# The last stage of an attention and expert kernel: bias rows, norm, output and mask loads put in another order

**Trace summary.** One profiled execution on the slowest core, in us unless ns is written; L12 is line 12 of the kernel. 1 busy time (PEld: TensorE's weight loads), 2 busy tenths in 40 slices (PEclk: granted clock), 3 DMA queues, 4 the chain that ended last, 5 costly groups with the idle time before them and its releaser, 6 DMA issues. The chain is left out here.

```text
span 3339.4 us, 68142 instructions
## 1 busy us (share of the span) xinstructions
PE 3276.8 (98%) x20848; PEld 1702.4 (51%) x20848; DVE 2899.4 (87%) x2990; ACT 2510.6 (75%) x5655; POOL 946.2 (28%) x1403
## 2 busy tenths in 40 slices
PE   7999999999999999999999999999999999899998
PEld 6444444444444444444444444444444444588887
DVE  7758999999999999999999999999999999477776
ACT  3557888888888888888888888888888888643443
POOL 2550222222222222222222222222222222244443
PEclk9999999999999999999999999999999999999999
DMA  6783333333333333333333233333333333355553
GB/s 195 206 237 52 55 55 57 58 58 57 57 57 55 60 58 57 57 56 57 55 55 55 55 55 55 55 55 55 55 55 55 55 55 65 113 167 162 158 154 120
DMA packets 139828, 271.66 MB, mean 81 GB/s; under 512 B 30128, under 2 KB 75248, under 8 KB 127280
## 3 DMA queue, kind: packets, MB, share of 16 engines
q1 hardware_dynamic: 137456, 266.71, 37.8%
q10 hardware_dynamic: 2112, 1.35, 0.2%
HBM read 173.59 MB, written 84.93 MB: 77 GB/s over the span
## 5 line engine op out<-in xcount | busy, mean ns | idle before, releaser
L946 DVE TENSOR_REDUCE half_max<-m_ps 128x1 f32<-128x1024 f32 x2006 | 2366.8, 1220 | 197.3 <-PE m_ps L873 192.7
L840 ACT ACTIVATE prob<-s_ps 128x512 f32<-128x512 f32 (+1 forms) x5120 | 2187.5, 522 | 408.2 <-PE s_ps L883 402.2
L883 PE MATMUL s_ps<-q_feat,k_feat 50*128 50x512 f32 (+1 forms) x5120 | 1535.1, 396 | 8.7 <-ACTq L830 5.9
L873 PE MATMUL m_ps<-k_feat,q_feat 48*128 48x512 f32 x4012 | 1358.3, 443 | 7.4
L883 PEld LDWEIGHTS s_ps<-q_feat,k_feat 50*128 50x128 f32 x5120 | 798.9, 184 | 981.5 <-ACT prob L840 869.1
L892 PE MATMUL a_ps<-prob,v_head 128*32 128x512 f32 x8192 | 1091.6, 605 | 0.0
L873 PEld LDWEIGHTS m_ps<-k_feat,q_feat 48*128 48x128 f32 x4012 | 595.0, 185 | 215.5 <-DVE half_max L946 214.2
L892 PEld LDWEIGHTS a_ps<-prob,v_head 128*32 128x32 f32 x8192 | 161.3, 108 | 249.1 <-issue 230.2
L682 POOL CAST shift<-row_max 128x16 fp32r<-128x16 f32 x63 | 12.3, 195 | 947.5 <-DVE row_max L948 947.5
L1214 ACT ACTIVATE g_hi<-g 128x512 fp32r<-128x512 f32 x128 | 80.9, 632 | 246.4 <-DVE g L1247 203.0
L675 POOL COPY v_head<-v_all 128x256 f32 (+1 forms) x64 | 25.3, 397 | 826.1 <-PE a_ps L892 826.1
(11 more groups left out here) (147 smaller groups left out, 1995.9 us busy)
## 6 DMA issues: line engine op xcount, KB each, us to landing
q_feat<-q_parts SPq DMA_DIRECT2D x384, 128.0 KB, 4.2
k_feat<-k_parts SPq DMA_DIRECT2D x384, 128.0 KB, 5.7
q_parts<-parts SPq DMA_DIRECT2D x32, 512.0 KB, 4.4
k_parts<-parts SPq DMA_DIRECT2D x32, 512.0 KB, 4.6
att_dram<-att SPq DMA_DIRECT2D x64, 256.0 KB, 6.7
mask_bc<-mask_b SPq DMA_DIRECT2D x128, 128.0 KB, 4.3
x_in<-in_x SPq DMA_DIRECT2D x16, 512.0 KB, 4.1
xn_dram<-xn SPq DMA_DIRECT2D x16, 512.0 KB, 4.8
```

The source lines that it names most:

```text
L840: act.activation(prob[tile(r, kt) % R][:, cols(j)], s_ps[slot(r, kt, j) % R][:, wide(j)], ACT.Exp).then_inc(exped, 1)
L873: ins = pe.matmul(m_ps[p % 2][:, k * BLK:(k + 1) * BLK], q_feat[r % 2][LOW, qt * P:(qt + 1) * P], k_feat[r % 2][LOW, key:key + BLK], start ...
L883: pe.matmul(s_ps[slot(r, kt, j) % R][:, wide(j)], k_feat[r % 2][UP, kt * P:(kt + 1) * P], q_feat[r % 2][UP, cols(j)], start=True, stop=Tru ...
L946: dve.tensor_reduce(half_max[r][:, p // 2, p % 2:p % 2 + 1], m_ps[p % 2][:, :], AX.X, ALU.max).then_inc(maxed, 1)
```

**Timings so far.**

| What | Value |
|---|---|
| median of three runs | 3339.52 us (3335.87 to 3341.75) |
| profiled execution | 3341.13 us, span 3339.4 us |
| TensorE busy | 3276.8 us, 98% |
| VectorE busy | 2899.4 us, 87% |
| ScalarE busy | 2510.6 us, 75% |
| GpSimd busy | 946.2 us, 28% |
| first matmul of the last stage | 2887.99 us |
| loads that SyncE issues ahead of b2's rows | 2887.77 to 2894.73 us |
| first mask load behind b2's rows | issued at 2901.61 us, lands in 4.20 us |
| projection (L1169) starts in the middle blocks | 3245.93 and 3272.77 us, among others |
| g_lo of the last pair on GpSimd | 3321.09 to 3322.36 us |
| statistics of the last block, stats and aggregate | 3327.21 to 3329.16 us |
| gamma pass and base of the last block | 3332.15 to 3334.63 us |
| last store issued | 3335.98 us |

**Computes.**

```python
x  = hidden_states                       # (4, 2048, 256), float32
xn = layernorm(x)
# attention: 16 heads of 16, over 2048 tokens
q, k, v = xn @ Wq.T + bq, xn @ Wk.T + bk, xn @ Wv.T + bv
att = softmax(q * SCALE @ k.T) @ v       # per head
# experts: 16, each takes half of the tokens by its routing scores
scores = softmax(xn @ wg + bg)           # route: top 2, normed over the batch
out = gelu(xg @ w1 + b1) @ w2 + b2       # per expert, xg = its chosen tokens
z   = xn + scatter_add(out)
ffn = (z - mean(z)) / sqrt(var(z) + 1e-5) * gamma + beta
result = x + (att @ Wo.T + bo) + ffn
```

**Change tried.** The wait for b2's parts and the placing of its rows move from ahead of the first block's mask loads to behind the second of them. The four bias matmuls of a block move from behind the last pair's products to ahead of them, and have a semaphore of their own for the mask rows; the sum of each of the first three tiles is handed to VectorE as soon as the last pair's products of that tile are done. The norm's three passes (scale, gamma, adding x) become two operations a tile: (z - mean) * gamma, which needs no rstd, and z * rstd + x. In the last block the divide comes behind the last gate, and the norm's last step, the addition of the projection and the store are done in two halves.

```diff
--- before.py
+++ after.py
@@ -1027,7 +1027,7 @@
     spread_chain = sem("e_spread")
     sums_in, inv_chain, sums_inverted, inverses_stored = sem("e_sums_in"), sem("e_inv_chain"), sem("e_sums_inverted"), sem("e_inverses_stored")
     masks_in, xn_in = t["masks_in"], t["xn_in"]
-    loaded = sem("e_loaded")
+    loaded, rows_in = sem("e_loaded"), sem("e_rows_in")
     num_in = sem("e_num_in")
     hidden = sem("e_hidden")
     gelu = sem("e_gelu")
@@ -1038,8 +1038,7 @@
     summed = sem("e_summed")
     z_done = sem("e_z")
     bn_done, mv_done, rstd_done, pool_chain = sem("e_bn"), sem("e_mv"), sem("e_rstd"), sem("e_pool")
-    normed = sem("e_normed")
-    scaled = sem("e_scaled")
+    centred = sem("e_centred")
     based = sem("e_based")
     spread_out, divided = sem("e_spread_out"), sem("e_divided")
     num_rounded, num_split = sem("e_num_rounded"), sem("e_num_split")
@@ -1059,7 +1058,7 @@
 
             def tokens(blk):
                 src = t["mask_b"][ds((blk // BPS) * E, E), ds((blk % BPS) * BLK, BLK)]
-                sp.dma_start(mask_rows[:, :], src.unsqueeze(0).broadcast_to([PARTS, E, BLK])).then_inc(loaded, 16)
+                sp.dma_start(mask_rows[:, :], src.unsqueeze(0).broadcast_to([PARTS, E, BLK])).then_inc(rows_in, 16)
                 sp.dma_start(z[:, :, :].rearrange("p t d -> p (t d)"), t["xn_dram"][ds(blk, 1)].rearrange("n p s -> (n p) s")).then_inc(loaded, 16)
                 sp.dma_start(x_in[:, :, :].rearrange("p (n t) d -> p n (t d)", n=KC),
                              t["moved_dram"][ds(blk * KC, KC)].rearrange("n p s -> p n s")).then_inc(loaded, 16)
@@ -1088,10 +1087,6 @@
             quotients(0)
             halves(1, 1)
             tokens(0)
-            sp.wait_ge(b2_split, 1)
-            for k in range(PARTS):
-                sp.dma_start(b2_rows[k * E:(k + 1) * E, :], b2_parts[:, k, :]).then_inc(b2_placed, 16)
-
             def step(blk, u, first=False, following=True):
                 if not first:
                     if following:
@@ -1103,6 +1098,10 @@
                     if q < 2 or following:
                         sp.wait_ge(gated, blk * EP + (q + 1) * QTR)
                         masks(blk + q // 2, (q + 2) % 4)
+                    if q == 1 and first:
+                        sp.wait_ge(b2_split, 1)
+                        for k in range(PARTS):
+                            sp.dma_start(b2_rows[k * E:(k + 1) * E, :], b2_parts[:, k, :]).then_inc(b2_placed, 16)
                     if q == 1 and not first:
                         sp.wait_ge(based, blk + 2)
                         tokens(blk)
@@ -1117,9 +1116,11 @@
                 for u in (1, 0):
                     step(i * 2 + 2 - u, u)
             step(NBLK - 1, 1, following=False)
-            store(NBLK - 1, 1)
+            for j in range(2):
+                sp.wait_ge(added, NBLK * 2 + 1 + j)
+                sp.dma_start(t["out_blocks"][NBLK - 1, :, 2 * j:2 * j + 2, :], res[1][:, 2 * j:2 * j + 2, :]).then_inc(stored[1], 16)
             for u in range(2):
-                sp.wait_ge(stored[u], 16 * (NBLK // 2))
+                sp.wait_ge(stored[u], 16 * (NBLK // 2 + u))
 
         @block.tensor
         def _(pe):
@@ -1145,7 +1146,9 @@
                         pe.wait_ge(z_done, blk * TPB + k + 1)
                     hi, lo = (part[:, k * P:(k + 1) * P] for part in (g_hi[e % 2], g_lo[e % 2]))
                     for m, (v, w) in enumerate(((hi, w2_hi), (hi, w2_lo), (lo, w2_hi))):
-                        ins = pe.matmul(o_ps[k], v, w[:, e, :], start=(e == 0 and m == 0), stop=False)
+                        ins = pe.matmul(o_ps[k], v, w[:, e, :], start=(e == 0 and m == 0), stop=(e == EP - 1 and m == 2))
+                    if e == EP - 1 and k < TPB - 1:
+                        ins.then_inc(summed, 1)
                 ins.then_inc(used, 1)
 
             def hand_out(blk):
@@ -1170,6 +1173,12 @@
                                                 start=(c == 0 and m == 0), stop=(c == KC - 1 and m == 2))
                     ins.then_inc(projected, 1)
 
+            def add_bias(blk):
+                pe.wait_ge(b2_placed, 16 * PARTS)
+                pe.wait_ge(rows_in, (blk + 1) * 16)
+                for k in range(TPB):
+                    pe.matmul(o_ps[k], mask_rows[:, k * P:(k + 1) * P], b2_rows[:, :], start=False, stop=False)
+
             def block_step(blk, u, last=True, following=True):
                 for e in range(EP):
                     if e + AHEAD < EP:
@@ -1178,14 +1187,11 @@
                         hide(blk + 1, 1 - u, e + AHEAD - EP)
                     if last and e == 0:
                         project(blk - 1)
+                    if e == EP - 1:
+                        add_bias(blk)
                     unhide(blk, u, e)
                     if e == 5:
                         hand_out(blk)
-                pe.wait_ge(b2_placed, 16 * PARTS)
-                pe.wait_ge(loaded, (blk + 1) * 48)
-                for k in range(TPB):
-                    pe.matmul(o_ps[k], mask_rows[:, k * P:(k + 1) * P], b2_rows[:, :],
-                              start=False, stop=True).then_inc(summed, 1)
 
             for e in range(AHEAD):
                 hide(0, 0, e)
@@ -1247,9 +1253,12 @@
                 dve.tensor_tensor(g[e % 2][:, :], g[e % 2][:, :], mask_bc[q % 2][:, e % QTR, :], ALU.mult).then_inc(gated, 1)
 
             def add_sum(blk):
-                dve.wait_ge(loaded, (blk + 1) * 48)
+                dve.wait_ge(loaded, (blk + 1) * 32)
                 for k in range(TPB):
-                    dve.wait_ge(summed, blk * TPB + k + 1)
+                    if k < TPB - 1:
+                        dve.wait_ge(summed, blk * (TPB - 1) + k + 1)
+                    else:
+                        dve.wait_ge(used, (blk + 1) * EP + 2)
                     dve.tensor_tensor(z[:, k, :], z[:, k, :], o_ps[k], ALU.add).then_inc(z_done, 1)
 
             def statistics(blk):
@@ -1262,35 +1271,33 @@
                     ins = dve.bn_aggr(mv[:, k, :], bn[:, k, :])
                 ins.then_inc(mv_done, 1)
 
-            def scale(blk):
-                dve.wait_ge(rstd_done, blk + 1)
+            def centre(blk):
+                wait_apart(dve, mv_done, blk + 1, t["passed"][0])
                 for k in range(TPB):
-                    ins = dve.tensor_scalar(z[:, k, :], z[:, k, :], mv[:, k, 0:1], rstd[:, k:k + 1], ALU.subtract, ALU.mult)
-                ins.then_inc(normed, 1)
-
-            def times_gamma(blk):
-                dve.wait_ge(normed, blk + 1)
-                dve.tensor_tensor(z[:, :, :], z[:, :, :], gamma_bc[:, :].unsqueeze(1).broadcast_to([P, TPB, D]),
-                                  ALU.mult).then_inc(scaled, 1)
+                    ins = dve.scalar_tensor_tensor(z[:, k, :], z[:, k, :], mv[:, k, 0:1], gamma_bc[:, :], ALU.subtract, ALU.mult)
+                ins.then_inc(centred, 1)
 
             def divide(blk):
                 dve.wait_ge(spread_out, blk + 1)
                 dve.tensor_tensor(num[:, :, :], num[:, :, :], inv_ps[:, :, :], ALU.mult).then_inc(divided, 1)
 
-            def rebase(blk):
-                dve.wait_ge(scaled, blk + 1)
-                dve.wait_ge(added, blk * 2 + 2)
-                dve.tensor_tensor(base[:, :, :], z[:, :, :], x_in[:, :, :], ALU.add).then_inc(based, 1)
+            def rebase(blk, tiles=range(TPB)):
+                wait_apart(dve, rstd_done, blk + 1, t["passed"][0])
+                wait_apart(dve, centred, blk + 1, t["passed"][0])
+                wait_apart(dve, added, blk * 2 + 2, t["passed"][0])
+                for k in tiles:
+                    ins = dve.scalar_tensor_tensor(base[:, k, :], z[:, k, :], rstd[:, k:k + 1], x_in[:, k, :], ALU.mult, ALU.add)
+                ins.then_inc(based, 1)
 
             def split_quotients(blk):
                 dve.wait_ge(num_rounded, blk + 1)
                 dve.tensor_tensor(num_lo[:, :, :], num[:, :, :], num_hi[:, :, :].bitcast(F32), ALU.subtract).then_inc(num_split, 1)
 
-            def add_quotients(blk, u):
-                dve.wait_ge(based, blk + 3)
+            def add_quotients(blk, u, pairs=range(2)):
+                dve.wait_ge(based, blk + 3 + pairs[0])
                 if not (isinstance(blk, int) and blk < 2):
                     dve.wait_ge(stored[u], (blk // 2) * 16)
-                for j in range(2):
+                for j in pairs:
                     dve.wait_ge(projected, blk * 2 + j + 3)
                     dve.tensor_tensor(res[u][:, 2 * j:2 * j + 2, :], y_ps[j][:, :, :], base[:, 2 * j:2 * j + 2, :],
                                       ALU.add).then_inc(added, 1)
@@ -1326,14 +1333,12 @@
                         add_sum(blk - 1)
                         statistics(blk - 1)
                     if last and e == AHEAD:
-                        scale(blk - 1)
-                    if last and e == AHEAD + 1:
-                        times_gamma(blk - 1)
+                        centre(blk - 1)
                     if last and e == AHEAD + 2:
```

(10 more changed lines are left out.)

**Outcome.** Run time stayed within half a per cent, down by 0.14%.

The changed kernel takes 3334.5 us (median of 20 runs, 3331.91 to 3337.76); the kernel before takes 3340.68 us in 20 runs beside them. The medians differ by 6.2 us. The ratio is 0.9986, interval 0.998 to 0.9992, that is 4.7 us, between 2.7 and 6.7 us. So it is faster by less than 0.2%, and by about half of the 10 us that were forecast. One execution of the kernel with the divide's new place alone, and one of the kernel before beside it, ran 22% and 6% longer at a lower clock and are left out of their medians.

What follows compares the result with a forecast made beforehand. The prediction took TensorE to bound the last stage's middle blocks, leaving gains only where it waits: 4.2 us at the start and 5.8 us in the tail, sum 10 us, so 3329.5 us, range 3325.5 to 3334.5.

Steps and rivals of the forecast that it cites:

- The middle blocks would give nothing: Last stage's middle blocks: TensorE busy all 26.84 us, no matmul removed, lighter VectorE work gains nothing.
- The bias rows would not cost TensorE more between the float32 products: Every block: rejects the opposing case of 0.8 us more a block, 13 us in all, 3343 us; slower given 0.04.
- Masks first would bring them 4.5 us sooner and give 4.2 us: Stage's start: masks of experts 8 on issued near 2895, landing near 2902, cutting VectorE's 4.92 us idling; gain 4.2 us.
- no later wait would hide the gain: Stage's start: the 4.2 us gain is kept in full, since TensorE is full afterwards.
- The tail, 5.8 us forecast: Last block: sums sooner 3.1 us, norm 2.2 us, half-length last store about 0.5 us; tail 5.8 us.
- forecast 3.1: Last block: swapped divide and gate, bias rows in the gap, sums tile by tile; sums end near 3324, not 3327.2.
- forecast 2.2: Last block's norm: centring overlaps 1.58 us rstd wait, 1.22 us gamma pass goes, slightly more overheads; 2.2 us.
- forecast 0.5: End of the last block: the last store is half as long, about 0.5 us.
- the 0.2% that was thought likely to be passed: Whole kernel: faster by over 0.2% given 0.77, within 0.2% given 0.19.

**Why the prediction was right in the tail and wrong at the start.**

The main cause of the measured gain is the last block, where nothing stands behind the norm: from the projection that TensorE does at its beginning to the end it takes 34.02 us in place of 39.96 us, and these 5.94 us account for the 6.2 us between the medians (2.7 to 6.7 us by the interval of the ratio). The forecast was 10 us: 5.8 us in the tail, which came, and 4.2 us at the stage's start, which did not.

**The middle blocks would give nothing: right.** TensorE fills all of a block. VectorE's share of a block fell from 19.76 to 17.52 us and the block stayed at 26.83 us. With the norm put back in three passes it was again 26.83 us.

**The bias rows would not cost TensorE more between the float32 products: right.** 26.83 us a block in either place, and 3335.1 us with them put back behind the last pair, against 3334.5 us.

**Masks first would bring them 4.5 us sooner and give 4.2 us: wrong. This is the step that failed.** The prediction had read that the masks were issued behind b2's rows and that VectorE idled 4.92 us for them, and took the one for the cause of the other. The load was issued 6.5 us sooner and took 10.54 us in place of 4.20 us, because the queue was still full with the loads issued ahead of it; x, the last of these, took 11.6 us. Counted from the stage's first matmul, the fifth gate, the first that needs these masks, started at 18.41 us, before at 18.55 us. The prediction named the 3 MB in the queue, but put too little time on them: it had the masks land near 2902 us, and they landed at 2905.5 us. Two runs show it. With b2's rows put back ahead of the masks that gate came at 18.10 us and the kernel took 3334.53 us, the same as with the whole change. With the 1 MB of z, x and mask rows issued behind the masks that gate came at 14.40 us, waited for gelu and not for a load, and the kernel took 3331.89 us. So some 4 us was the right size for VectorE's wait, but b2's rows weren't what made it. A second part of the step missed too, that no later wait would hide the gain: with the gate 4.0 us sooner the first projection came only 2.1 us sooner, as TensorE was full from 13.57 us on.

The Trainium skill, page "DMA: Bandwidth & Descriptors", section "Queues, rings and completion order", says that on each of the DMA engines the descriptors of a queue are consumed in ring order. The trace agrees: the masks took 10.54 us behind the other loads and landed right behind x, and 4.20 us when they were issued late, with the DMA engines 38% busy.

**The start shorter by 1.6 us in the one profile is not shown to be an effect of the change.** Seven kernels were profiled in which z and x are loaded ahead of the masks, with b2's rows ahead of the masks in three and behind them in four. In these the start is 35.4 to 35.8 us in the four in which TensorE's clock fell to 0.50 (1.2 GHz) behind its pause of 2.4 to 2.6 us, and 34.0 to 34.7 us in the three in which it stayed at 1.00 (2.4 GHz) behind one of 1.5 to 2.3 us. One of the four with the low clock has the masks first. The twelve matmuls behind the pause took 2.93 us in the kernel before and 1.69 us in the changed one. The two groups part already at the stage's first matmul, where all seven kernels do the same: in the first microsecond the granted clock was 0.96 to 1.00 in the four and 0.50 to 0.69 in the three. What sets that was not tried, and with one profile of each kernel a part of the load order in it isn't ruled out. The Trainium skill, page "TensorE: Matmul & The Clock Gate", Part 1, section "What's actually happening", says that the number of matmuls at the low clock at a kernel's start varies from run to run of one kernel. These profiles are of seven kernels, and agree as far as the clock of the same first matmuls differed between them.

**The tail, 5.8 us forecast, 5.94 us measured: the mechanisms came as forecast, the terms were off by up to 0.8 us.** That the sum is so near is luck, as the errors of the three terms (0.65 and 0.3 us too little, 0.8 us too much) cancel.

- The sums come 3.75 us sooner; forecast 3.1. TensorE did the last pair's products at full clock and without a wait, where it had waited 2.29 us and run at half clock; the prediction had the wait and not the clock. Two parts do this, and they overlap. The divide behind the last gate, put alone into the kernel before, gives 2.94 us; with everything else changed and the divide in its old place the sums are still 2.40 us sooner, by the bias rows in TensorE's pause and the tiles handed over one by one. Both together give 3.75 us and not 5.3, since VectorE's num_lo is then what the sums wait for. With the bias rows behind again and the rest of the change the sums are 0.11 us later and the tail 34.07 us. So of what brings the sums forward the divide's place is the larger part, and beside it the bias rows' new place is worth nearly nothing here. Over the whole tail the changed kernel loses 1.28 us without the divide's new place and 1.71 us without the new norm.
- The norm and the last additions take 1.39 us less; forecast 2.2. The three-pass norm in the otherwise changed kernel took 8.94 us from the statistics to the last addition, against 7.35 us, and the whole kernel 3337.66 us. Three things were mis-sized. GpSimd's rstd, now beside VectorE's centring, was ready 1.9 us behind the statistics and not 1.5 us. VectorE began 0.37 us after it, behind three waits taken apart, where it had been 0.03 us. And the last operations in halves, with a scalar and two tensors a tile, took 3.12 us in place of 2.54 us, 0.6 us more where the forecast's terms leave 0.4. The centring took 1.67 us and not 1.4, which cost nothing, as it ended 0.1 us ahead of rstd.
- The last store ends 0.79 us sooner behind the last addition; forecast 0.5.

**The time.** With no gain at the start and 5.9 us in the tail the same sum gives 3333.6 us from the first median of 3339.5 us; 3334.5 us was measured, at the upper edge of the range, and the gain fell just below the 0.2% that was thought likely to be passed.

**What to carry to other kernels.**

A wait for a load that ends late has two possible causes, a late issue and a full queue, and the rows tell them apart only if the bytes issued ahead are counted: 6.5 us sooner into the queue was worth nothing, 1 MB less ahead made the start 2.1 us shorter. Where two changes shorten the same wait, each measured without the other looks good (2.94 and 2.40 us) and both together give less than their sum (3.75 us), so look for the wait that stands behind the one removed. In a stage in which one engine is full, only the start and the tail pay, and there the order and form of a few operations on an engine that has time to spare elsewhere were worth 6 us in 40.

**What the runs showed of the hardware.**

- A multiplication of two 128x512 float32 tiles on VectorE took 0.62 to 0.69 us where GpSimd's g_lo did not run, and up to 1.57 us beside it. The Trainium skill, page "SBUF — State Buffer", section "Who interferes with whom", says that a two-tensor operation with both inputs in SBUF contends with GpSimd's reads; the gates agree. With the three-pass norm in the otherwise changed kernel the last gate came to lie beside it and took 1.30 us in place of 0.70 us, and the last pair's products started 21.35 us into the tail in place of 21.14 us.
- Four operations with a scalar and two tensors on 128x256 took 1.67 us in the last block, where no g_lo ran, and 2.69 to 2.71 us for the second of the two kinds in the middle blocks, where it ran beside them.
- TensorE's granted clock fell to half behind pauses of 2.41 to 2.58 us in four profiles and did not behind pauses of 1.54 to 2.26 us in three, at the same place of the stage. In the last block of the kernel before it fell behind a pause of 2.29 us.
